# A normalised adjacency product in fp32: where the digits of z live, and when the buffers of their places stop taking loads

**Profile.** One profiled execution on the slowest core, in us unless ns is written; L12 is line 12 of the kernel. 1 busy time (PEld: TensorE's weight loads), 2 busy tenths in 40 slices (PEclk: granted clock), 3 DMA queues, 4 the chain that ended last, 5 costly groups with the idle time before them and its releaser, 6 DMA issues.

```text
span 964.7 us, 15721 instructions
## 1 busy us (share of the span) xinstructions
PE 880.6 (91%) x6308; PEld 818.6 (85%) x6308; DVE 535.1 (55%) x559; ACT 556.5 (58%) x982; POOL 118.1 (12%) x173
## 2 busy tenths in 40 slices
PE   0277899899899999999999999999999999999997
PEld 0166899799899999999999998989988888888885
DVE  5262251051141434165333146999988888888885
ACT  2834423325424254628866557854488787787785
POOL 4010200010000101012222103312100000000000
PEclk9999999999999999999999999999999999999999
DMA  9999999999999999999999999899999999999910
GB/s 342 418 421 420 422 418 403 414 416 405 423 416 417 415 415 419 421 420 419 419 422 417 416 420 416 348 414 363 339 423 418 397 387 390 391 385 388 388 69 33
DMA packets 53799, 373.39 MB, mean 387 GB/s; under 512 B 6096, under 2 KB 6224, under 8 KB 9312
## 3 DMA queue, kind: packets, MB, share of 16 engines
q1 hardware_dynamic: 52416, 368.14, 93.8%
q0 software_dynamic: 1312, 4.26, 1.3%
HBM read 368.18 MB, written 4.19 MB: 386 GB/s over the span
## 4 chain that ended last, share of the span: by engine, by line
PE 68%; DMA 27%; ACT 3%; SPq 1%; issue 1%; DVE 0%; POOL 0%; ACTq 0%
PE main_ps L900 33%; DMA block_sb<-adj 14%; PE main_ps L929 11%; PE main_ps L937 11%; PE main_ps L931 10%; DMA guest_sb<-rows_adj 7%; DMA block_sb<-rows_adj 4%; DMA guest_sb<-adj 2%; ACT block_sb L1008 1%; ACT guest_sb L1008 1%; PE turn_ps L946 1%; PE z_ps L878 1%; PE main_ps L910 1%; SPq L732 1%; SPq L729 1%
## 5 line engine op out<-in xcount | busy, mean ns | idle before, releaser
L900 PE MATMUL main_ps<-z_sb,block_sb 128*128 128x129 f32 (+1 forms) x3712 | 432.7, 277 | 21.0 <-DMA block_sb<-adj 20.0
L900 PEld LDWEIGHTS main_ps<-z_sb,block_sb 128*128 128x128 f32 x3712 | 424.8, 193 | 25.5 <-DMA block_sb<-adj 25.1
L1008 ACT ACTIVATE block_sb<-block_sb 128x2048 f32<-128x2048 f32 (+3 forms) x101 | 146.2, 1449 | 186.3 <-DMA block_sb<-rows_adj 186.3
L806 DVE TENSOR_TENSOR low_sb<-block_sb,high_sb 128x1024 fp32r<-128x1024 f32 x174 | 206.0, 1228 | 24.8 <-ACT high_sb L1040 24.3
L778 DVE TENSOR_TENSOR total_sb<-total_sb,main_ps 128x516 f32<-128x516 f32 (+1 forms) x98 | 67.5, 689 | 242.2 <-PE main_ps L900 242.1
L1040 ACT ACTIVATE high_sb<-block_sb 128x1024 fp32r<-128x1024 f32 x174 | 173.9, 1050 | 47.2 <-issue 37.6
L929 PE MATMUL main_ps<-high_sb,zhi_sb 128*128 128x512 f32 x456 | 180.1, 395 | 0.0
L931 PE MATMUL main_ps<-high_sb,zlo_sb 128*128 128x512 f32 x456 | 178.0, 390 | 0.0
L937 PE MATMUL main_ps<-low_sb,zhi_sb 128*128 128x512 f32 x456 | 122.5, 390 | 0.0
L900 PE MATMUL main_ps<-z_sb,guest_sb 128*128 128x129 f32 (+1 forms) x832 | 100.7, 281 | 17.4 <-issue 11.0
L900 PEld LDWEIGHTS main_ps<-z_sb,guest_sb 128*128 128x128 f32 x832 | 98.1, 197 | 18.2 <-issue 11.3
(11 more groups left out here) (55 smaller groups left out, 452.6 us busy)
## 6 DMA issues: line engine op xcount, KB each, us to landing
block_sb<-adj SPq DMA_DIRECT2D x203, 1024.0 KB, 9.1
block_sb<-rows_adj SPq DMA_DIRECT2D x74, 1024.0 KB, 10.4
guest_sb<-adj SPq DMA_DIRECT2D x53, 1024.0 KB, 7.9
guest_sb<-rows_adj SPq DMA_DIRECT2D x17, 1024.0 KB, 9.2
x_sb<-x SPq DMA_DIRECT2D x16, 256.0 KB, 9.6
out<-y_sb POOLq DMA_DIRECT2D x16, 256.0 KB, 4.4
wT_sb<-wT SPq DMA_DIRECT2D x1, 64.0 KB, 2.4
bias_sb<-b POOLq DMA_DIRECT2D x1, 64.0 KB, 7.0
```

Source lines behind the costliest of these rows:

```text
L806: nc.vector.tensor_tensor(low_sb[slot_of[n]][:, 2 * h:2 * h + 2], slot_ap(slot_of[n])[:, 2 * h:2 * h + 2], high_sb[(2 * k + h) % HALVES][: ...
L900: mm = nc.tensor.matmul(stat_tile(pair, c, width), tile[:, a, c * P:(c + 1) * P], z_sb[:, j, a, 0:width], start=first and a == 0 and c % 2 ...
L1008: nc.scalar.activation(piece, piece, ACT.Copy, accum_out=pieces_sb[:, s % 2, a, which:which + 1]).then_inc(pieces_done, 1)
```

**Starting point.**

| what | value |
|---|---|
| median of 3 runs | 966.53 us (964.02 to 967.06) |
| the profiled execution: its own time / its span | 966.45 us / 964.7 us |
| TensorE matmul busy | 880.6 us (91%) |
| VectorE / ScalarE / GpSimd busy | 535.1 / 556.5 / 118.1 us |
| granted TensorE clock, mean | 0.991 of full |
| moved by DMA | 373.39 MB, mean 387 GB/s |
| loads of 1 MB | 347 (203 + 74 + 53 + 17) |
| digit products (456 instructions of each of three lines, 4 a block) | 114 blocks |
| fp32 products (3712 + 832 instructions, 32 a block) | 142 blocks |

**Task.**

```python
h = jnp.maximum(_layernorm(x, axis=-1), 0.0)
A_hat = adj + jnp.eye(n, dtype=adj.dtype)
d_inv_sqrt = A_hat.sum(axis=1) ** (-0.5)
A_norm = d_inv_sqrt[:, None] * A_hat * d_inv_sqrt[None, :]
return x + (A_norm @ h) @ W.T + b
```

**Change tried.** The digits of z used by products inside the strips are made anew, when needed, in a ring of two places (`ring_high`, `ring_low`). The digits for the blocks that are loaded again are made in the last strip, instead of each in its own strip. Tail slots are eight instead of seven and stop taking loads at strips 7 to 14 instead of 6 to 11. The totals 12 to 15 no longer take a load in strips 0 and 1, and all totals are zeroed at once. The lists of kept bands, of blocks loaded ahead and of digit blocks are new.

```diff
+RING = 2
-BANDS = [6, 5, 3, 2, 2, 3, 1, 5, 0, 0, 1, 0, 1, 0, 0, 0]
-AHEAD = [0, 13, 30, 36, 17, 7, 5, 1, 0, 0, 2, 4, 3, 0, 0, 0]
-LOWER_DIGITS = [0, 0, 0, 0, 0, 0, 0, 0, 1, 0, 0, 0, 0, 3, 5, 6]
+BANDS = [5, 5, 4, 2, 2, 3, 2, 5, 0, 1, 0, 1, 0, 0, 0, 0]
+AHEAD = [0, 12, 22, 23, 16, 7, 5, 2, 0, 0, 1, 5, 4, 3, 0, 0]
+LOWER_DIGITS = [0, 0, 0, 2, 1, 3, 0, 4, 7, 0, 0, 0, 8, 4, 3, 5]
-DIGITS_FROM = 6
-ONE_SET_FROM = 10
-LONG_FROM = 6
+ONE_SET_FROM = 9
+LONG_FROM = 9
-TAIL_ENDS = [10, 11, 9, 6, 6, 10, 11]
+TAIL_ENDS = [11, 8, 12, 13, 14, 11, 7, 9]
-TOTALS_FROM, TOTALS_END = 12, 1
...
-        for i in range(s + 1, n if s > TOTALS_END else TOTALS_FROM):
+        for i in range(s + 1, n):
...
-            digits = [c for c in range(DIGITS_FROM, i - 1) if (i, c) not in taken][:LOWER_DIGITS[i]]
+            digits = [c for c in range(i - 1) if (i, c) not in taken][:LOWER_DIGITS[i]]
...
-                add("ACT", ("zhi", s), 0.62, (s, 0), ("zsc", s))
-                add("DVE", ("zlo", s), 0.75, (s, 0), ("zhi", s))
+                add("ACT", ("zhi", s), 0.62, (n - 1, 0.1), ("zsc", s))
+                add("DVE", ("zlo", s), 0.75, (n - 1, 0.1), ("zhi", s))
...
-        return HALVES + self.n - 1 - j
+        return HALVES + RING + self.n - 1 - j
...
+            def ring_low(g):
+                j, place, _, _ = plan.gens[g]
+                dve.wait_ge(ring_high_ready, ring_high_place[g])
+                high, low = ring_sb[place]
+                nc.vector.tensor_tensor(low[:], z_sb[:, j, :, 0:D], high[:], ALU.subtract).then_inc(ring_low_ready, 1)
...
-                pe.wait_ge(zlo_ready, zlo_place[j])
+                if n in plan.in_ring:
+                    zhi, zlo = ring_sb[plan.gens[plan.gen_of[n]][1]]
+                    pe.wait_ge(ring_low_ready, ring_low_place[plan.gen_of[n]])
+                else:
+                    zhi, zlo = zdigits_sb[j]
+                    pe.wait_ge(zlo_ready, zlo_place[j])
...
+            def ring_high(g):
+                j, place, _, before = plan.gens[g]
+                act.wait_ge(z_ready, j + 1)
+                if before is None:
+                    wait_slot_left(act, TAIL_AT + (HALVES + place) // 2)
+                else:
+                    act.wait_ge(splits_done, split_place[plan.gens[before][2][-1]])
+                nc.scalar.activation(ring_sb[place][0][:], z_sb[:, j, :, 0:D], ACT.Copy).then_inc(ring_high_ready, 1)
...
-            def zero_totals(k):
-                if k == TOTALS_FROM // 4:
-                    wait_slot_left(pool, SLOTS + len(GUESTS))
-                nc.gpsimd.memset(total_sb[:, 4 * k:4 * k + 4], 0.0).then_inc(totals_zeroed, 1)
+                if s == 0:
+                    for k in range(NS // 4):
+                        nc.gpsimd.memset(total_sb[:, 4 * k:4 * k + 4], 0.0).then_inc(totals_zeroed, 1)
```

More of the change, by code:

```diff
@@ L176, in sort @@
         self.group_of = {k: g for g in self.groups for k in self.members[g]}
-        self.digit_columns = sorted({self.loads[k][2] for k in self.group_of})
+        self.in_ring = {k for k in self.group_of if self.window(k) < self.n}
+        self.digit_columns = sorted({self.loads[k][2] for k in self.group_of if k not in self.in_ring})
         self.assign_banks()
-        assert len(self.finals) == n and self.digit_columns[0] >= DIGITS_FROM
-        assert HALVES + n - DIGITS_FROM <= 2 * len(TAIL_ENDS)
+        assert len(self.finals) == n
+        assert HALVES + RING + n - self.digit_columns[0] <= 2 * len(TAIL_ENDS)
     def assign_banks(self):
@@ L221, in list_strips @@
             before = [("early", q) for q, (_, i, _, kept) in enumerate(self.early) if i == s and not kept]
-            add("DVE", ("own", s), 0.78, (s, 0), ("rows", s), ("zero", s // 4), *before[-1:])
+            add("DVE", ("own", s), 0.78, (s, 0), ("rows", s), *before[-1:])
             for k in self.row_loads[s]:
@@ L236, in list_strips @@
             if s in self.digit_columns:
-                add("ACT", ("zhi", s), 0.62, (s, 0), ("zsc", s))
-                add("DVE", ("zlo", s), 0.75, (s, 0), ("zhi", s))
-        for k in range(n // 4):
-            add("POOL", ("zero", k), 2.0, (0, 0) if k < 3 else (TOTALS_END, 0), ("scale", 0))
+                add("ACT", ("zhi", s), 0.62, (n - 1, 0.1), ("zsc", s))
+                add("DVE", ("zlo", s), 0.75, (n - 1, 0.1), ("zhi", s))
     def list_early(self):
@@ L251, in list_early @@
                 previous = k
-            self.add("DVE", ("early", q), 0.78, (s, 0.5), ("stat", ks[-1]), ("zero", i // 4), *([("own", i)] if kept else []))
+            self.add("DVE", ("early", q), 0.78, (s, 0.5), ("stat", ks[-1]), *([("own", i)] if kept else []))
     def list_loads(self):
@@ L268, in list_loads @@
                 self.add("DVE", ("lo", k), 2.55, (w, 1), ("hi", k))
-                self.add("PE", ("spl", k), 2.72, (w, 1), ("lo", k), ("zlo", j))
+                self.add("PE", ("spl", k), 2.72, (w, 1), ("lo", k), *([] if k in self.in_ring else [("zlo", j)]))
     def list_digits(self):
@@ L301, in late_needs @@
         needs = [("stat", k) for k in self.kind if self.kind[k] == "stat" and first <= self.loads[k][2] < first + 4]
+        needs += [("spl", k) for k in self.in_ring if first <= self.loads[k][2] < first + 4]
         return needs + [("zlo", j) for j in range(first, first + 4) if j in self.digit_columns]
@@ L333, in run @@
         self.splits, self.taken, self.turned, self.carried = [], [], [], []
+        self.gens, self.gen_of, ring = [], {}, [None] * RING
         low_count = spl_count = 0
         self.sum_order = {s: [] for s in range(n)}
-        first_late = SLOTS + len(GUESTS) + 1
-        ends = SLOT_ENDS + [end for _, end in GUESTS] + [TOTALS_END]
+        first_late = SLOTS + len(GUESTS)
+        ends = SLOT_ENDS + [end for _, end in GUESTS]
         holder = [None] * (first_late + len(LATE_GUESTS))
@@ L424, in run @@
                         leaving = [retired(TAIL_AT + q) for q in range((HALVES + 1) // 2)]
+                    elif kind == "rhi" and self.gens[key[1]][3] is None:
+                        leaving = [retired(TAIL_AT + (HALVES + self.gens[key[1]][1]) // 2)]
                     elif kind == "zhi":
                         leaving = [retired(TAIL_AT + self.digit_half(key[1]) // 2)]
-                    elif kind == "zero" and key[1] == TOTALS_FROM // 4:
-                        leaving = [retired(first_late - 1)]
                     elif kind == "zsc":
@@ L463, in run @@
             if key[0] == "hi":
-                self.splits.append(key[1])
+                k = key[1]
+                self.splits.append(k)
+                if k in self.in_ring:
+                    j = loads[k][2]
+                    held = [g for g in ring if g is not None and self.gens[g][0] == j]
+                    if not held:
+                        place = min(range(RING), key=lambda r: -1 if ring[r] is None else
+                                    self.splits.index(self.gens[ring[r]][2][-1]))
+                        g, before = len(self.gens), ring[place]
+                        ring[place], held = g, [g]
+                        self.gens.append((j, place, [], before))
+                        users = [("spl", u) for u in self.gens[before][2]] if before is not None else []
+                        self.add("ACT", ("rhi", g), 0.62, (windows[k], 0.2), *users)
+                        self.add("DVE", ("rlo", g), 0.75, (windows[k], 0.2), ("rhi", g))
+                        waiting["rhi", g] = {u for u in users if u not in done}
+                        waiting["rlo", g] = {("rhi", g)}
+                        for u in users:
+                            followers.setdefault(u, []).append(("rhi", g))
+                        followers["rhi", g] = [("rlo", g)]
+                        ready_at["rhi", g] = max([start] + [done.get(u, 0.0) for u in users])
+                        if not waiting["rhi", g]:
+                            open_now["ACT"].append(("rhi", g))
+                    g = held[0]
+                    self.gen_of[k] = g
+                    self.gens[g][2].append(k)
+                    if ("rlo", g) not in done:
+                        waiting["spl", k].add(("rlo", g))
+                        followers.setdefault(("rlo", g), []).append(("spl", k))
+                    work["spl", k][3].append(("rlo", g))
             if key[0] == "take":
@@ L503, in preln_gcn_kernel @@
     zlo_place, nsum_place, rsum_place = places("DVE", "zlo"), places("DVE", "nsum"), places("DVE", "rsum")
-    rest_place, zero_place = places("DVE", "rest"), places("POOL", "zero")
+    rest_place = places("DVE", "rest")
+    ring_high_place, ring_low_place = places("ACT", "rhi"), places("DVE", "rlo")
     sum_order = plan.sum_order
@@ L534, in preln_gcn_kernel @@
         z_sb = sb("z_sb", [P, NS, TILES, WIDE])
-        total_at = -(-nc.sbuf_base // 32) * 32
         total_sb = sb("total_sb", [P, NS, TILES, WIDE])
@@ L561, in preln_gcn_kernel @@
```

(46 more changed lines are left out.)

**Predicted.** TensorE was taken to set the end, with DMA not the limit late. 966.5 us plus 2.7 us of TensorE work minus 5 us of gaps gave 964 us, 8 times in 10 between 955 and 973 us.

**Effect.** Change in run time: +0.35%.

The kernel after takes 970.08 us (median of 13 runs, 965.58 to 972.09), the kernel before 966.53 us in the same runs: ratio 1.0035, 95% interval 1.0023 to 1.0048, that is 3.4 us slower, between 2.2 and 4.6 us. The profiled execution took 970.08 us with a span of 968.2 us. TensorE was busy for 882.5 us (880.6 before), VectorE for 539.8 us (535.1) and ScalarE for 557.9 us (556.5). There are 346 loads, 145 fp32 blocks and 111 digit blocks.

A forecast was written before the change was run, and what follows sets the result against it.

The forecast's parts named there:

- 2.7 us more work for TensorE: Block products on TensorE: 111 digit blocks instead of 114, 3 x 0.91 us more, 2.7 us added to the time.
- 5 us of gaps: TensorE's waits for blocks up to 690 us: more slots in strips 7 to 14 and new order win a quarter of 19.7 us.
- The strongest way to slower: Last strip: late digit pairs on busy VectorE and one standing slot fewer delay final products; 8 us of waits, 977 us.
- The premise that ten digit pairs are made in the last strip: Last strip: ten digit pairs of z made there, where VectorE is already busy for 46.1 of 50 us.

**Why the prediction was wrong.**

The prediction was 964 us: 2.7 us more work for TensorE, 5 us of gaps won. The time rose by 3.4 us.

**The main cause of the measured outcome is TensorE's extra work at the end.** The new lists leave 111 digit blocks instead of 114, so three more blocks are multiplied in fp32, at 3.56 us instead of 2.65 us each. The prediction had this term at 2.7 us, and it was right in kind and about right in size: in the profiled executions TensorE was busy 2.5 us longer from 600 us to the end (358.6 to 361.1 us), and 1.9 us longer in all. The kernel before, with nothing changed but three digit blocks turned into fp32 blocks, took 969.09 us, 0.39% more (0.23 to 0.54), as much as the whole change (0.35%, 0.23 to 0.48). The spans of the two profiled executions differ by 3.5 us; the other 1.0 us are two small gaps of TensorE between 600 and 750 us.

The Trainium skill, "FP8 and Floating Point Precision", section "TensorE Precision Notes", says that true FP32 takes four passes through the array. An estimate from it, 16 products x 129 columns x 4 at 2.4 GHz, taking one column a cycle, is 3.44 us a block; the trace has 3.56 us at a granted clock of 1.00 (450 instructions in 50 us, 32 a block).

**The step that failed is the 5 us of gaps.** The prediction took 19.7 us of waits of TensorE for loads between 100 and 690 us, and put a quarter of them on more buffers in strips 7 to 14 and on the new order. Those waits came out at 21.9 us, and the idle time up to 600 us at 78.6 instead of 78.0 us.

Most of them were out of the buffers' reach. Ahead of 350 us lie 16.3 of the 19.7 us, where no buffer was added: the added ones serve strips 7 and later, and z of strip 6 is projected only at 396.7 us. The new order did not win there either: the waits for loads from 100 to 350 us rose to 20.7 us (18.1 us with the new order of strips 0 to 3 alone in the kernel before, 17.7 us with three digit blocks put back into the kernel after). From 350 to 600 us they did fall, from 3.4 to 0.7 us, but waits for sums of VectorE rose from 0.9 to 2.4 us, and TensorE's idle time fell by 1.2 us only (4.3 to 3.1). The buffers by themselves did not bring even this: the new places with the lists of the kernel before left 3.9 us of waits for loads there.

A row beside the waits should have warned: from 100 to 350 us DMA was at a share of 1.01 and moved 415 GB/s before and 413 GB/s after, so it had no idle time from which a load could have come sooner. That this is why the early waits stayed is read from the rate; no run tried it. The Trainium skill, "Perfetto Trace Analysis", section "Roofline", gives about 435 GB/s as what the 16 DMA engines of one core can move; the trace agrees, no stretch of 20 us or more passes 425 GB/s.

Nor does TensorE's time ahead of 600 us count in full: 5.3 us of unused TensorE work in strips 4 to 9 cost 2.2 us (0.23%, 0.09 to 0.38), and in its profiled execution the gaps from 450 to 600 us shrank from 4.3 to 0.8 us; the same work in strips 13 to 15 cost 6.8 us (0.70%, 0.55 to 0.84). Work behind 600 us counts in full, work ahead of it in part.

**The places were mis-read too.** In the kernel before DMA's share fell below 0.99, between 50 and 900 us, only from 600 to 700 us (0.94 and 0.95), so there places could have been the limit. But there TensorE had no gap to win, and with the change the loads fell from 354 to 297 GB/s in 650 to 700 us.

**The strongest way to slower was named, and small here.** Late digits and the smaller number of standing places were put at 8 us of waits; the kernel after shows 1.0 us of gaps between 600 and 750 us. The premise that ten digit pairs are made in the last strip did not hold: six of the ten were made from 480 to 568 us, and only four behind 600 us, where the kernel before makes three. The danger itself is real: the ring and the new places with the lists of the kernel before took 975.37 us, 1.05% more, with 2.3 and 4.0 us of gaps in 600 to 650 and 700 to 750 us. With three digit blocks put back into the kernel after, it took 980.35 us, 1.40% over the kernel before. So the new lists with fewer digit blocks avoid most of these gaps, and the loss of 3.4 us is what remains when they are traded for three fp32 blocks.

**What stays open** is why the ring leaves less room. Thirteen digit pairs are remade on VectorE between 600 and 700 us, 9.7 us of work; as many unused subtractions in the kernel before, 9.0 us, cost 1.9 us (0.19%, 0.05 to 0.34), not 10. What ended TensorE's gaps from 600 to 750 us is mixed. With the new places and the old lists, 2.2 of 6.3 us ended with a digit pair of the ring, 1.8 us with a sum that was held up by the store of an earlier output, 1.7 us with a load. With three digit blocks put back, 3.3 of 9.6 us ended with pairs of the ring, 1.8 us with that store, 2.3 us with loads. The places of the digits, the time at which a pair is remade and ScalarE's share of the pairs were not tried apart.

The early part of the change moved the time by nothing that is clear of noise: the new order of strips 0 to 3 without the load on the totals, alone in the kernel before, gave a ratio of 1.0006 (0.9992 to 1.0020).

**What to carry to other kernels.**

Before counting a wait for a load as a gap to be won, look at when it happens and at the DMA rate in the same stretch. Buffers that are added later can't reach it. Here, at full rate, more buffers alone won nothing, while new lists shortened waits for loads that were in part replaced by waits for another engine. Extra work among such waits cost less than half of its length here. Behind the last of them work on the full engine was paid in full, so count its instructions in that stretch first; here three blocks were nearly the whole result. A late rank in a list is not a late start: look in the trace when the work is done. A buffer layout and lists tuned for another one don't mix: either half of such a change, tried alone, may tell more of the mismatch than of its own price.

**What the runs showed of the hardware that was not expected.**

Three stretches of the kernel after, TensorE alone (busy time, clock, DMA share, GB/s):

```profile
100.00:105.00 5.00, 4.93 (x32) 0.71 1.02 421
105.00:115.00 10.00, 7.71 (x67) 1.00 1.01 421
115.00:125.00 10.00, 7.56 (x42) 0.66 1.01 421
```

The granted clock fell to 0.71 and 0.66 of full, so in part to the lower of its two levels (1.2 of 2.4 GHz), around the waits for loads of 2.7 us (until 100.1 us) and 3.6 us (until 117.4 us); in the stretch of 10 us between it stood at 1.00. The two blocks behind these waits took 5.20 and 6.70 us on TensorE, the two between them 3.77 and 3.84 us. In the kernel before it was 0.83 in 90 to 100 us and 0.84 in 105 to 115 us, around waits of 3.2 and 2.7 us. With three digit blocks put back into the kernel after it was 0.91 or 0.92 in stretches of 20 us behind 600 us, in which TensorE stood idle for 1.9 to 2.3 us. The early drops lie far ahead of 600 us, where added TensorE time cost less than half of its length.
